# Larger loads of queries and keys in attention, bias rows through DRAM, and three moved pieces of VectorE's work

## What was changed

Queries and keys are stored in DRAM in all three variants (high, high, low for the queries, high, low, high for the keys), each half as soon as it is made, and the columns of Wq and Wk are permuted on the host so that a row of the load is one piece. A group then loads keys in one DMA and queries in four, all issued by SyncE. At the end of attention, `own_result` and `sum_ctx` come in other steps. In the first experts the bias rows are split on 9 partitions, stored to DRAM and loaded as two rows; the low half of the normed input is made by VectorE; ScalarE's work is reordered and its table load by hand goes; the fill of other constants comes after slot 2; slot 14's addition comes in the middle of `prepare`.

```diff
@@ -107,7 +107,7 @@
         v32 = sb("v32", [128, VRING, NBG, HB, 2, DH], F32)
-        QM = sb("QM", [96, 2, QG, HQ, TG], F16)
+        QM = sb("QM", [96, 2, HQ, QG, TG], F16)
         KS = sb("KS", [96, 2, QG, TG], F16)
@@ -138,7 +138,7 @@
         w_hi, w_lo = sem("w_hi"), sem("w_lo")
-        STACK = 16 * (NVAR * HQ + NVAR)
+        STACK = 16 * (HQ + 1)
         chunks = [slice(k, min(k + CHUNK1, PAIRS)) for k in range(0, PAIRS, CHUNK1)]
@@ -159,13 +159,6 @@
             return WR[:, k % 2, 0:(pairs.stop - pairs.start) * 3 * 128].rearrange("p (k c) -> p k c", c=3 * 128)
-
-        def stack_queries(eng, p, var_):
-
-            src = scratch[p, 0, (0, 1, 0)[var_]].rearrange("(g h d) t -> h d g t", g=QG, h=HQ)
-            for hh in range(HQ):
-                a = 32 * var_ + DH * hh
-                eng.dma_start(QM[a:a + DH, p, :, hh, :], src[hh]).then_inc(stacked[p], 16)
@@ -184,15 +177,25 @@
                 need(sp, stacked[p], STACK * (j // 2))
-                for c, low in ((1, k_lo), (0, q_lo)):
-                    sp.wait_ge(low, j + 1)
-                    nc.sync.dma_start(scratch[p, c].rearrange("h w t -> w h t"), qk16[:, c]).then_inc(qk_stored, 16)
-                sp.wait_ge(qk_stored, 32 * j + 32)
+                for c, half, made, done in ((1, 0, k_hi, k_stored), (0, 0, q_hi, q_stored),
+                                            (1, 1, k_lo, k_stored), (0, 1, q_lo, q_stored)):
+                    sp.wait_ge(made, j + 1)
+                    to = scratch[p, c].rearrange("v w t -> w v t")
+                    if half == 0:
+                        to = to[:, 0:3:2] if c else to[:, 0:2]
+                        nc.sync.dma_start(to, qk16[:, c, 0].unsqueeze(1).to_broadcast([128, 2, TG])).then_inc(done, 16)
+                    else:
+                        nc.sync.dma_start(to[:, 1 if c else 2], qk16[:, c, 1]).then_inc(done, 16)
                 need(sp, scored, TPG * (j - 1))
...
                     sp.wait_ge(zeroed, j + 1)
-                for var_ in range(NVAR if j else NVAR - 1):
-                    stack_queries(nc.sync, p, var_)
+                sp.wait_ge(k_stored, 32 * j + 32)
+                keys = scratch[p, 1].rearrange("v (m g) t -> (v m) g t", g=QG)
+                nc.sync.dma_start(KS[:, p], keys).then_inc(stacked[p], 16)
+                sp.wait_ge(q_stored, 32 * j + 32)
+                queries = scratch[p, 0].rearrange("v (d h g) t -> h (v d) g t", h=HQ, g=QG)
+                for hh in range(HQ):
+                    nc.sync.dma_start(QM[hh:NVAR * HQ * DH:HQ, p, hh], queries[hh]).then_inc(stacked[p], 16)
@@ -277,7 +280,7 @@
                             last = nc.tensor.matmul(S[n % 2][64 * hh:64 * hh + 64, u, 256 * half:256 * half + 256],
-                                                    KS[:, p, g, c0:c0 + 64], QM[:, p, g, :, c0:c0 + 64],
+                                                    KS[:, p, g, c0:c0 + 64], QM[:, p, :, g, c0:c0 + 64],
                                                     start=(half == 0), stop=True, skip_group_check=True)
@@ -384,12 +387,12 @@
                 act.wait_ge(q_scaled, j + 1)
-                need(act, qk_stored, 32 * j)
+                need(act, q_stored, 32 * j)
                 nc.scalar.activation(qk16[:, 0, 0], sq[:], ACT.Identity, bias=W["bq"][:, 0:1]).then_inc(q_hi, 1)
...
                 act.wait_ge(k_done, j + 1)
-                need(act, qk_stored, 32 * j)
+                need(act, k_stored, 32 * j)
                 nc.scalar.activation(qk16[:, 1, 0], BK, ACT.Identity, bias=W["bk"][:, 0:1]).then_inc(k_hi, 1)
@@ -402,17 +405,6 @@
                                          scale=1.0 / WSCALE).then_inc(v_out, 1)
-
-            def stack_keys(j):
-                p = j % 2
-                act.wait_ge(qk_stored, 32 * j + 32)
-                need(act, scored, TPG * (j - 1))
-                for var_, half in enumerate((0, 0, 1)):
-                    src = scratch[p, 1, half].rearrange("(g r) t -> r g t", g=QG)
-                    nc.scalar.dma_start(KS[32 * var_:32 * var_ + 32, p, :, :], src).then_inc(stacked[p], 16)
-                if j == 0:
-                    act.wait_ge(zeroed, 1)
-                    stack_queries(nc.scalar, p, NVAR - 1)
@@ -459,12 +451,8 @@
                     c_high(i + 2)
-                if t == 1 and i + 1 == 0:
-                    stack_keys(0)
                 if t == 1 and has(i + 2):
                     logarithm(i + 2)
-                if t == 1 and i + 1 > 0 and has(i + 1):
-                    stack_keys(i + 1)
@@ -608,15 +596,17 @@
                     dve.wait_ge(own_biased, 1)
-                if t == 0 and OWN <= i - 2 < G:
-                    own_result(i - 2)
-                if t == 2 and i in (G - 1, G):
-                    sum_ctx(i - 1)
+                if i == G and t < 2:
+                    sum_ctx(OWN + t)
+                if i == G and t == 2:
+                    own_result(OWN)
+                if t == 0 and i - 2 == OWN + 1:
+                    own_result(OWN + 1)
...
-def first_ffn(nc, sem, block, P, W, X, XT, XSTATS, XH, XL, SC, STATS, WR, WH, WL, V, C, ins):
+def first_ffn(nc, sem, block, P, W, X, XT, XSTATS, XH, XL, SC, STATS, WR, WH, WL, V, C, ins, b2_scratch):
@@ -635,7 +625,7 @@
         BR2 = sb("b2_halves", [128, (E0 + 1) * D], F16)
-        b2, b2h = sb("b2_rows", [33, (E0 + 1) * D], F32), sb("b2_high", [33, (E0 + 1) * D], F16)
+        b2, b2h = sb("b2_rows", [E0 + 1, D], F32), sb("b2_both", [E0 + 1, 2, D], F16)
         TRI = sb("TRI", [128, 128], F32)
@@ -724,7 +715,7 @@
-            nc.sync.dma_start(b2[:], ins["b2_rows"].partition_broadcast(33)).then_inc(b2_loaded, 16)
+            nc.sync.dma_start(b2[:], ins["b2_rows"].rearrange("(e d) -> e d", d=D)).then_inc(b2_loaded, 16)
             nc.sync.dma_start(before[:], ins["before"].rearrange("p (k c) -> p k c", k=4)).then_inc(earlier_loaded, 16)
@@ -735,8 +726,16 @@
-            for name, tile in V.items():
+            for k, (name, tile) in enumerate(V.items()):
+                if k == 6:
+                    sp.wait_ge(b2_split, 3)
+                    nc.sync.dma_start(b2_scratch.rearrange("k e d -> e k d"), b2h[:]).then_inc(b2_stored, 16)
                 nc.sync.dma_start(tile[:], laid(name, tile)).then_inc(sem("d_w_loaded"), 16)
+                if k == 14:
+                    sp.wait_ge(b2_stored, 16)
+                    for half in range(2):
+                        row = b2_scratch[half].rearrange("e d -> (e d)").partition_broadcast(1)
+                        nc.sync.dma_start(BR2[32 * half:32 * half + 1, :], row).then_inc(b2_made, 16)
             for q in range(3, E0 + 1):
@@ -751,13 +750,15 @@
                 if q == 0 and c == 0:
-                    pe.wait_ge(n_lo, b + 1)
+                    pe.wait_ge(n_hi, b + 1)
                 if n == 0 and c == 2:
...
                 for k, (a, x) in enumerate(((WH, XH), (WL, XH), (WH, XL))):
+                    if q == 0 and c == 0 and x is XL:
+                        pe.wait_ge(n_lo, b + 1)
                     last = nc.tensor.matmul(P[:, c, :], a[:, w, wc], x[:, group(b)],
@@ -771,7 +772,7 @@
                     if n == 0:
-                        pe.wait_ge(b2_made, 4)
+                        pe.wait_ge(b2_made, 32)
                     nc.tensor.matmul(BY[u].rearrange("p (j d) -> p j d", d=D), W["one_rows"][:],
@@ -838,26 +839,28 @@
         def _(act):
-            nc.scalar.preload_act_table_set(TABLES)
+            def square(b):
+                act.wait_ge(n_centred, b + 1)
+                nc.scalar.activation(HS[:, b, 0, :], BN[b], ACT.Square).then_inc(n_squared, 1)
+
+            square(0)
             act.wait_ge(spread, 4)
...
             nc.scalar.activation(spreads[:], spreads[:], ACT.Exp, scale=-0.5).then_inc(spread_root, 1)
-            for b in range(GO):
-                act.wait_ge(n_centred, b + 1)
-                nc.scalar.activation(HS[:, b, 0, :], BN[b], ACT.Square).then_inc(n_squared, 1)
+            square(1)
             for b in range(GO):
...
                 nc.scalar.activation(HS[:, b, 0, :], HS[:, b, 0, :], ACT.Exp, scale=-0.5).then_inc(n_rstd, 1)
-            act.wait_ge(scores_ready, 3)
-            nc.scalar.activation(flat, flat, ACT.Exp).then_inc(scores_ready, 1)
             for b in range(GO):
...
                                      ACT.Copy).then_inc(xt_out, 1)
+            act.wait_ge(scores_ready, 3)
+            nc.scalar.activation(flat, flat, ACT.Exp).then_inc(scores_ready, 1)
@@ -893,30 +896,30 @@
         def _(pool):
+            nc.gpsimd.memset(BR2[:], 0.0).then_inc(b2_split, 1)
             for r in range(ROUNDS):
...
                     nc.gpsimd.memset(offers[:, r, k:k + 1], (k + 1) << (2 * (ROUNDS - 1 - r))).then_inc(offered, 1)
-            nc.gpsimd.memset(TRI[:], 0.0).then_inc(made, 1)
-            pool.wait_ge(made, 1)
-            nc.gpsimd.affine_select(out=TRI[:], in_=TRI[:], compare_op=ALU.is_gt, fill=-1.0, base=0,
```

(73 more changed lines are left out.)

## What the kernel has to compute

```python
# layer 0: attention over sequences (softmax over the query axis), residual through tanh(g)
q = (queries @ Wq + bq).reshape(N, L, H, D)          # 16 heads of 8
k = (keys @ Wk + bk).reshape(N, S, H, D)
v = (values @ Wv + bv).reshape(N, S, H, D)
sm = jax.nn.softmax(einsum('nlhd,nshd->nlhs', q, k) / sqrt(D), axis=1)
x = x + tanh(g_xattn[0]) * (einsum('nlhs,nshd->nlhd', sm, v).reshape(N, L, H * D) @ Wo + bo)
# layer 0: 8 experts and a shared one; the top 2*S entries of all scores together pass
scores = jax.nn.softmax(xf @ gate_weight.T, axis=-1).T
vals, idx = jax.lax.top_k(scores.reshape(-1), k)
h = jax.nn.gelu(einsum('sd,edf->esf', xf, W1) + b1[:, None, :])
y = einsum('esf,efd->esd', h, W2) + b2[:, None, :]
out = einsum('es,esd->sd', gate, y) + (jax.nn.gelu(xf @ Ws1 + bs1) @ Ws2 + bs2)
# layer 1: attention by delays (FFT), then 32 small experts, top 6, and a shared pair
```

## Baseline

| what | before |
|---|---|
| time, median of 3 runs | 496.33 us (493.05 to 533.93) |
| profiled execution: time | 491.74 us |
| its span, slowest core (7) | 490.0 us; cores 479.7 to 490.0 |
| busy in the span | TensorE 87%, VectorE 76%, ScalarE 72%, GpSimd 68% |
| DMA | 33414 packets, 41.30 MB, 26395 of them under 2 KB |
| issues of a load of queries | 188 of 32 KB (SyncE) in the page's count |
| issues of a load of keys | 48 of 128 KB (ScalarE) |

### Its profile

The page is one execution under the profiler, slowest core; times in us unless marked ns, Lnnn a source line. Parts: engine busy times, 40 slices in busy tenths (PEclk is TensorE's granted clock), DMA queues, the critical chain, the costliest instruction groups (busy, mean ns, idle before and its releaser), DMA issues. The chain is left out here.

```text
span 490.0 us, 15703 instructions; the slowest of 8 cores (479.7 to 490.0 us)
## 1 busy us (share of the span) xinstructions
PE 424.5 (87%) x6079; PEld 259.0 (53%) x6079; DVE 373.7 (76%) x891; ACT 353.3 (72%) x658; POOL 333.7 (68%) x370
## 2 busy tenths in 40 slices
PE   1667798999999999899864998999997979999996
PEld 1223465665666566566541465667775745444442
DVE  5635698998989889699768688777859566889563
ACT  3436587887888878687435899899987467978653
POOL 1504588888888877688648878899998200097765
PEclk9967799999999999899899799999999888999999
DMA  4266356666665555544104011111100000000000
GB/s 124 86 184 165 106 148 185 179 186 183 178 178 152 122 147 154 166 142 121 29 3 108 2 43 46 45 44 45 45 1 1 2 0 1 1 3 0 1 21 23
DMA packets 33414, 41.30 MB, mean 84 GB/s; under 512 B 4483, under 2 KB 26395, under 8 KB 33340
## 3 DMA queue, kind: packets, MB, share of 16 engines
q1 hardware_dynamic: 26268, 33.87, 23.6%
q10 hardware_dynamic: 7072, 6.43, 5.7%
HBM read 31.37 MB, written 8.91 MB: 82 GB/s over the span
## 5 line engine op out<-in xcount | busy, mean ns | idle before, releaser
L552 DVE TENSOR_REDUCE mx<-P 128x16 bf16<-128x1024 f32 x64 | 77.2, 1206 | 21.3 <-PE P L279 20.2
L933 POOL TENSOR_TENSOR HL<-HS,HH 128x512 f16<-128x512 f32 x72 | 82.5, 1157 | 14.0 <-ACT HH L878 13.2
L487 POOL TENSOR_TENSOR zh<-ES 128x512 f32<-128x512 f32 x64 | 82.8, 1294 | 10.0 <-ACT ES L421 9.7
L421 ACT ACTIVATE ES<-P 128x1024 f32<-128x1024 f32 x64 | 65.5, 1023 | 8.5 <-PE P L224 8.4
L876 ACT ACTIVATE HS<-P,WR 128x512 f32<-128x512 f32 x72 | 50.9, 707 | 12.0 <-PE P L761 11.0
L496 POOL TENSOR_TENSOR VV<-v,rz 128x256 f32<-128x256 f32 x64 | 39.8, 622 | 24.1 <-DVE rz L564 20.3
L784 PE MATMUL P<-WL,HH 128*128 128x128 f16 x288 | 51.7, 219 | 0.0
L784 PE MATMUL P<-WH,HL 128*128 128x128 f16 x288 | 51.7, 219 | 0.0
L784 PE MATMUL P<-WH,HH 128*128 128x128 f16 x288 | 51.7, 219 | 0.0
L878 ACT ACTIVATE HH<-P,WR 128x512 f16<-128x512 f32 x72 | 50.9, 706 | 0.0
L279 PE MATMUL P<-QM,KS 96*64 96x256 f16 x512 | 42.3, 289 | 9.7 <-DMA QM<-qk_scratch 6.7
(11 more groups left out here) (358 smaller groups left out, 1332.8 us busy)
## 6 DMA issues: line engine op xcount, KB each, us to landing
qk_scratch<-qk SPq DMA_DIRECT2D x32, 256.0 KB, 4.1
KS<-qk_scratch ACTq DMA_DIRECT2D x48, 128.0 KB
QM<-qk_scratch SPq DMA_DIRECT2D x188, 32.0 KB
WR<-in_experts SPq DMA_DIRECT2D x9, 514.5 KB, 3.9
xg<-in_xT SPq DMA_DIRECT2D x16, 256.0 KB, 4.6
cg<-in_ctxT SPq DMA_DIRECT2D x16, 256.0 KB, 4.8
WR<-in_experts SPq DMA_DIRECT2D x8, 384.0 KB, 3.8
X<-in_xT SPq DMA_DIRECT2D x1, 512.0 KB, 5.3
```

The source lines that it names most:

```text
L421: nc.scalar.activation(ES[:, n % ERING], s, ACT.Exp, scale=DH ** -0.5 / WSCALE ** 2).then_inc(exped, 1)
L487: nc.gpsimd.tensor_tensor(zh[:, n % ZRING], e[:, :, 0:L // 2], e[:, :, L // 2:L], ALU.add).then_inc(halved, 1)
L552: nc.vector.tensor_reduce(mx[:, n % 2], S[n % 2].rearrange("p u (h l) -> p (u h) l", l=L), AX.X, ALU.max).then_inc(maxed, 1)
L933: nc.gpsimd.tensor_tensor(HL[:, n % 2, c], HS[:, n % 2, c], HH[:, n % 2, c], ALU.subtract).then_inc(low_done, 1)
```

## Measured

Faster: a run takes 4.3% less time than it did.

The changed kernel took 473.69 us (median; 470.18 at its fastest) against 494.69 us for the kernel before on the same chips: a ratio of 0.9568, 95% interval 0.9471 to 0.9665. The forecast was 484.5 us with a range of 476 to 493: the direction was right, but the gain was 21 us where 12 were forecast.

What follows compares the result with a forecast made beforehand. VectorE was taken to set the pace in steady attention, with TensorE also waiting for loads. Terms 5 + 2 + 1 + 2.3 + 1.5, nearly 12 us, off 496.33 gave 484.5 us, range 476 to 493.

Steps and rivals of the forecast that it cites:

- two smaller moves: End of attention: moving VectorE's product of its own columns, about 1 us; slot between the constants: sums no longer delayed, about 1.5.
- Of 8 us of waits for loads, 5 come back: Steady attention: TensorE's score product waits roughly 8 us for query and key loads; fewer, larger loads take back 5.
- The first groups bring 2 us: First attention groups, 28 to 54 us, where waits are longest: fewer load issues bring perhaps 2 us.
- Moving the last sums of attention brings 1 us: End of attention: VectorE sat 1.56 us on the product of its own columns; moving it brings about 1.
- Earlier Gelu brings 2.3 us: Start of experts: bias rows through DRAM, low halves by VectorE, one table load less; Gelu starts about 2.3 us earlier.
- Sums in the middle of the second layer's constants bring 1.5 us: Slot between the constants: four constants, 2.66 us, no longer delay its sums, which free TensorE's bank; about 1.5 us back.
- Strongest way to the other side: Attention: five large loads land later, each group waits 1 us more, bias rows return late; 507 us; slower given 0.05.

## Afterwards

### Why the forecast had the direction and half the gain

The main cause of the measured 21 us is that attention's products no longer wait for their loads from DRAM. With the loads, their stores and their layout put back, everything else changed, the kernel took 482.5 us, 0.9789 of the kernel before, where the changed one took 473.7 us, 0.9568 of it. On the median core of the profiled executions that is 10.7 us of 18.1. The second cause is the earlier start of the experts: with it alone put back, the median core took 4.0 us more. The forecast had 7 us for the loads (5 and 2), 2.3 for the start of the experts and 2.5 for two smaller moves. Point by point:

- *Of 8 us of waits for loads, 5 come back, since VectorE is 92% busy and keeps the rest.* This is the step that failed: the term is mis-sized. The 64 tiles of attention became 7.3 us shorter with all of the change, and 8.8 us longer again with the loads put back. VectorE kept nothing back: in a stretch of 26 us it simply became busier, 23.80 to 24.22 us. The row that made VectorE the pacemaker had TensorE at 24.92 of the same 26 us, so VectorE was not the busiest engine there. The 8 us were TensorE's idle time on one core, summed only where the profile named a load as the last releaser. That sum did not tell that the score product started within 0.2 us of its last load in 11.2 of 16 groups (2.5 in the changed kernel), nor what else hangs on it: with the loads put back, TensorE was idle for 20.8 us and busy for 190.2 in the 64 tiles at a granted clock of 0.971, in the changed kernel for 14.2 and 187.2 at 0.983 (medians of the cores).
- *The first groups bring 2 us.* They brought more: the first Exp came 3.0 us earlier (1.8 on a second chip) and the first two groups took 28.5 us where they took 30.3 (medians of the periods, added).
- *Moving the last sums of attention brings 1 us.* The stretch from the last Exp to the next stage fell from 11.3 to 9.7 us, and stayed at 9.7 or 9.8 in every run; all of them kept the move, so that the move made the 1.6 us is not shown apart.
- *Earlier Gelu brings 2.3 us.* Measured 3.2, and the experts' next 64 chunks gained 1.4 to 1.9 more; with the start put back the median core took 4.0 us more. ScalarE's own work was to end 8.4 us into the stage and ended 7.5 us in (core 7), with VectorE's cast ahead of it at 0.43 us and not 1.21 as beside GpSimd.
- *Sums in the middle of the second layer's constants bring 1.5 us.* The last stretch of the experts fell by 1.1 us, and TensorE's 2.46 us of idle time there went; no run undid it.
- *Strongest way to the other side: the larger loads come late behind the extra stores, 507 us.* A group's loads took less time from the first issue to the last landing, 6.1 us from 8.6. But a neighbour of that fear is real: the same bytes in fifteen loads on the one queue took 540 us.

The other 3 us between 18.1 and 21 lie between the median core and the slowest, which the forecast did not treat apart. Before, the odd cores were the slow ones, by 6.7 us (means of eleven executions); in the changed kernel the two kinds are within 1 us (means of five). Putting the loads back cost the even cores 6 us and the odd ones 13.

What in the loads made the difference is not settled. From the issue of a group's last store to its first load it took 4.5 us before and 4.3 after (4.6 on a second chip), so the extra bytes stored do not show as a delay there. Of the 2.5 us by which the loads of a group became shorter, SyncE's issuing gave 1.8 (5.0 us before, 3.2 after, medians of all cores), and the time from the last issue to the last landing 0.8 (4.0 and 3.2). Three parts of the change can stand behind this:

- The size of the pieces. The same five loads in pieces of 1 KB instead of 4 KB took 6.8 us a group. The kernel lost 2.0 us on the median core of its profiled execution, and 5.2 in the mean over its executions.
- The queue and place of the keys' issue. With keys issued by ScalarE the loads took 7.0 us a group; the kernel lost 1.9 us in the profiled execution, and 4.6 in the mean.
- The number of issues on SyncE. That fifteen can set the pace is shown by the run of 540 us. The odd and even cores point the same way: a 32 KB load took 0.43 us to issue on the odd cores and 0.30 on the even ones, twelve of them 5.4 and 4.1 us, and it is the odd cores that gained most. What else may differ between these cores was not looked into, and no run had twelve loads of queries with nothing else changed.

By the means over executions (466.9 us for the changed kernel, on two other chips) the first two could make up the whole 9.7 us that the loads are worth there; by the profiled executions they make less than half. So none of the three is sized by these runs. Storing high halves early was not tried apart, nor was the number of partitions that one load covers (8 before, 24 after).

The Trainium skill, in *DMA: Bandwidth & Descriptors*, section "Rules for kernel authors", advises to coalesce many small transfers, and says that spreading DMAs over SP and ACT only saves issue time. The runs agree with the first: fifteen loads in place of five cost 66 us. As to the second, moving one issue to ScalarE took 0.3 us of issuing from SyncE, and the kernel lost 1.9 us in the profiled execution and 4.6 in the mean, with the issue coming later (39.5 us and not 36.6 in the second group).

The Trainium skill, in *SBUF — State Buffer*, section "Who interferes with whom", says that a VectorE cast and a GpSimd operation can block each other over a shared pair of ports. The trace agrees: the same cast took 1.21 and 1.87 us beside GpSimd's work on the bias rows, and 0.43 us without it.

### What to carry to other kernels

When a pipeline reloads what it has stored, compare the landing of each group's last load with the start of its consumer; if the two coincide in most groups, the loads set the start of the work, however small the summed waits look. Then write down the whole circle of the issuing queue (stores, their landing, every issue with its length, the other loads), on more than one core, since an issue blocks all that stand behind it. Where an effect is of a few us, set the spans of all executions beside those of the profiled one before calling a part of a change small. An operation's length beside a busy neighbour engine is not its length when that neighbour's work goes away.

### What the runs showed of the hardware that was not expected

- SyncE's issue of a 32 KB load (8 adjacent partitions, 4 pieces of 1 KB each) took 0.43 us on the four odd cores and 0.30 us on the four even ones, in the kernel before and again with the loads put back. The odd cores' spans were longer, too: 489.0 against 482.1 us (medians of four), and 482.3 against 472.8. The changed kernel's issues of queries (96 KB) took 0.71 us on all eight cores, and its parities do not differ steadily: odd minus even is 1.7 us in one profile and -4.1 in the other.
- The price of an issue is not set by its bytes or its pieces alone: 32 KB in 8 rows of 4 KB, on every fourth partition, took 0.60 us to issue; 96 KB in 24 such rows took 0.71 us, and 0.76 us in pieces of 1 KB. Which of the step over partitions and the shape of the source makes the difference to 0.30 and 0.43 us was not tried.
